# TensorE side jobs of an attention and expert kernel, issued whole or in two halves in neighbouring steps

## The edit

The side jobs named in `IN_HALVES`, when they stand at steps 21 to 171, are issued on PE in two parts: the first half of the tiles one step earlier (after that step's own side jobs and ahead of its scores), the second half at the step of the table. The signal to DVE comes after the second half, so DVE's own instructions stay as they are. Several table entries move: most jobs of a query block one or two steps later, and the expert weight turns from consecutive steps to every second step.

```diff
 for _w in range(EARLY_W, W_GROUPS):
-    at_step(FIRST_STEP[2 * NG + 1 + (_w - EARLY_W) // 4] + 5 + (_w - EARLY_W) % 4, "expert_weights", _w)
+    at_step(FIRST_STEP[2 * NG + 1 + (_w - EARLY_W) // 4] + (6 if _w < EARLY_W + 4 else 8) + 2 * ((_w - EARLY_W) % 4),
+            "expert_weights", _w)
...
-        _when = (*(_first[NG] + 4 + k for k in range(NORM_PARTS)), _first[NG + 1] + 3, _first[NG + 1] + 4, _first[NG + 1] + 5,
-                 _first[NG + 2] + 3, _first[NG + 2] + 4, _first[NG + 3] + 2, _first[NG + 3] + 3, _first[NG + 3] + 5, _first[NG + 3] + 7)
+        _when = (*(_first[NG] + 4 + k for k in range(NORM_PARTS)), _first[NG + 1] + 4, _first[NG + 1] + 5, _first[NG + 1] + 6,
+                 _first[NG + 2] + 4, _first[NG + 2] + 6, _first[NG + 3] + 2, _first[NG + 3] + 3, _first[NG + 3] + 6, _first[NG + 3] + 8)
...
+IN_HALVES = ("q_operand", "expert_weights", "project", "x2_turn", "logits", "gates_turn", "b2_add")
+HALVED = {w: n for n in range(FIRST_STEP[NG] + 1, N_STEPS) for w in SIDE.get(n, ()) if w[0] in IN_HALVES}
+FIRST_HALF = {}
+for _w, _n in HALVED.items():
+    FIRST_HALF.setdefault(_n - 1, []).append(_w)
...
             def side(what, a):
-                if (what, a) in MISC_USE and what != "gates_turn" and MISC_USE[what, a] > 1:
+                job(what, a, first=(what, a) not in HALVED, last=True)
+
+            def job(what, a, first, last):
+                tiles = range(0 if first else TB // 2, TB if last else TB // 2)
+                if first and (what, a) in MISC_USE and MISC_USE[what, a] > 1:
                     pe.wait_ge(misc_read, MISC_USE[what, a] - 1)
...
                 if what == "expert_weights":
                     pe.wait_ge(w_in[a % STAGED], 16 * (a // STAGED + 1))
-                    for f in range(FT):
+                    for f in tiles:
                         ins = turn(misc4[:, f, :], raw[:, a % STAGED, f, :], identf[:])
-                    ins.then_inc(misc_filled, 1)
+                    if last:
+                        ins.then_inc(misc_filled, 1)
                 if what == "q_operand":
                     j, g = UNITS[a]
                     pe.wait_ge(q_ready, j + 1)
-                    for c in range(2):
+                    for c in range(0 if first else 1, 2 if last else 1):
...
                     side(what, a)
+                for what, a in FIRST_HALF.get(n, ()):
+                    job(what, a, first=True, last=False)
                 if n < N_STEPS:
                     scores(n)
```

More of the change, by code:

```diff
@@ L969, in side @@
                     pe.wait_ge(attnT_ready, NORM_PARTS * (a + 1))
-                    for i in range(TB):
+                    for i in tiles:
                         ins = nc.tensor.matmul(misc4[:, i, :], attnT[:, P * i:P * i + P], wo_sb[:], start=True, stop=True)
-                    ins.then_inc(misc_filled, 1)
+                    if last:
+                        ins.then_inc(misc_filled, 1)
                 if what == "x2_turn":
                     pe.wait_ge(xn2_ready, a + 1)
-                    for i in range(TB):
+                    for i in tiles:
                         ins = turn(misc4[:, i, :], xn[:, a % 2, i, :], identf[:])
-                    ins.then_inc(misc_filled, 1)
+                    if last:
+                        ins.then_inc(misc_filled, 1)
                 if what == "logits":
-                    for i in range(TB):
+                    for i in tiles:
                         t = TB * a + i
@@ L982, in side @@
                                                start=True, stop=True)
-                    ins.then_inc(misc_filled, 1)
+                    if last:
+                        ins.then_inc(misc_filled, 1)
                 if what == "gates_turn":
                     pe.wait_ge(gates_ready, a + 1)
-                    pe.wait_ge(misc_read, MISC_USE[what, a] - 1)
-                    for i in range(TB):
+                    for i in tiles:
                         ins = turn(misc[0:E, P * i:P * i + P], gates[:, i, :], identf[:])
-                    ins.then_inc(misc_filled, 1)
+                    if last:
+                        ins.then_inc(misc_filled, 1)
                 if what == "b2_add":
-                    for i in range(TB):
+                    for i in tiles:
                         ins = nc.tensor.matmul(misc4[:, i, :], gT[:, P * i:P * i + P], b2_sb[:], start=True, stop=True)
-                    ins.then_inc(misc_filled, 1)
+                    if last:
+                        ins.then_inc(misc_filled, 1)
                 if what == "y_turn":
                     pe.wait_ge(y_ready, (E - 1) * (a + 1))
-                    for i in range(TB):
+                    for i in tiles:
                         ins = turn(misc4[:, i, :], y_acc[:, a % 2, P * i:P * i + P], identf[:])
-                    ins.then_inc(misc_filled, 1)
+                    if last:
+                        ins.then_inc(misc_filled, 1)
             pe.wait_ge(kop_ready, NT)
```

## The computation

```python
x = x + _L0_attn_ref(_layernorm(x), Wq, bq, Wk, Wv, bv, Wo, bo)
x = x + _L0_ffn_ref(_layernorm(x), gate_w, w1, b1, w2, b2)

# attention: scores = q k / sqrt(8), masked
attn = jax.nn.softmax(jnp.where(allowed, scores, neg), axis=-1)
out = jnp.einsum('bhqk,bkhd->bqhd', attn, v).reshape(B, T, D) @ Wo + bo

# experts
probs = jax.nn.softmax(jnp.einsum('bsd,ed->bse', x, gate_w), axis=-1)
topk_probs, topk_idx = jax.lax.top_k(probs, 2)
h = jax.nn.gelu(jnp.einsum('bsd,fed,bske->bskf', x, w1, oh) + jnp.take(b1, topk_idx, axis=0))
y = jnp.einsum('bskf,def,bske->bskd', h, w2, oh) + jnp.take(b2, topk_idx, axis=0)
out = jnp.sum(y * topk_probs[..., None], axis=-2)
```

## The kernel as it stood

| | before |
|---|---|
| time, median of 3 runs | 546.75 us (546.3 to 547.05) |
| the profiled execution's own time | 549.15 us |
| its span | 547.3 us |
| PE busy | 489.4 us (89%) |
| ACT busy | 446.1 us (82%) |
| DVE busy | 321.3 us (59%) |
| mean granted TensorE clock | 0.98 |
| chain that ended last, by engine | PE 43%, ACT 23%, issue 9%, DVE 5%, POOL 3% |
| exponentials (L501), x316 | 270.4 us busy, 31.1 us idle before them, 30.5 us of it until scores (L1036) |

### Profiler output for the unedited kernel

The page is one execution under the profiler, slowest core; times in us unless marked ns, Lnnn a source line. Parts: engine busy times, 40 slices in busy tenths (PEclk is TensorE's granted clock), DMA queues, the critical chain, the costliest instruction groups (busy, mean ns, idle before and its releaser), DMA issues.

```text
span 547.3 us, 8941 instructions
## 1 busy us (share of the span) xinstructions
PE 489.4 (89%) x3410; PEld 252.1 (46%) x3410; DVE 321.3 (59%) x703; ACT 446.1 (82%) x553; POOL 54.1 (10%) x53
## 2 busy tenths in 40 slices
PE   1965779799999999999999999998999899999995
PEld 1864222222322232321212222376788788888884
DVE  6787594665724564423232124289976776666665
ACT  1557579689899988999999999986788778787883
POOL 4110300000000006000001300393000000000000
PEclk9989599899999999999999999999999999999999
DMA  7502010000000200000000300011112111211210
GB/s 208 155 15 65 0 21 18 4 11 11 13 11 5 63 12 1 13 5 8 3 7 2 68 1 12 0 30 38 41 56 60 38 44 41 73 53 44 64 52 19
DMA packets 17740, 18.98 MB, mean 35 GB/s; under 512 B 2256, under 2 KB 11392, under 8 KB 17568
## 3 DMA queue, kind: packets, MB, share of 16 engines
q1 hardware_dynamic: 17696, 18.39, 12.3%
HBM read 15.17 MB, written 1.11 MB: 30 GB/s over the span
## 4 chain that ended last, share of the span: by engine, by line
PE 43%; ACT 23%; issue 9%; DVE 5%; POOL 3%; SPq 1%; DMA 0%; ACTq 0%; DVEq 0%
ACT probs L501 20%; PE pv L1091 13%; PE ring L1074 12%; PE pv L1053 8%; PE ring L1036 4%; POOL w_parts L432 2%; PE misc L881 2%; DVE probs L850 2%; ACT h_sb L513 1%; POOL w_parts L430 1%; ACT h_hi L518 1%; SPq L356 1%; PE misc L992 1%; PE misc L971 1%; PE misc L981 1%
## 5 line engine op out<-in xcount | busy, mean ns | idle before, releaser
L501 ACT ACTIVATE probs<-ring 128x1024 f32<-128x1024 f32 (+10 forms) x316 | 270.4, 1011 | 31.1 <-PE ring L1036 30.5
L1053 PE MATMUL pv<-probs,v_op 128*32 128x512 f32 (+11 forms) x1376 | 162.4, 545 | 10.5 <-DVE probs L850 10.0
L1036 PE MATMUL ring<-q_op,k_op 64*128 64x512 bf16 (+11 forms) x688 | 108.2, 353 | 14.3 <-ACT probs L501 7.0
L513 ACT ACTIVATE h_sb<-ring,b1T 128x512 f32<-128x512 f32 x128 | 80.9, 683 | 34.9 <-PE ring L1074 29.5
L875 DVE TENSOR_TENSOR h_lo<-h_sb,h_hi 128x1024 fp32r<-128x1024 f32 x64 | 79.9, 1257 | 37.9 <-ACT h_hi L518 37.9
L850 DVE TENSOR_TENSOR probs<-probs,mask 128x400 f32<-128x400 f32 (+11 forms) x76 | 50.6, 691 | 82.4 <-ACT probs L501 82.1
L1036 PEld LDWEIGHTS ring<-q_op,k_op 64*128 64x128 bf16 x688 | 27.3, 94 | 146.3 <-ACT probs L501 121.3
L1074 PE MATMUL ring<-x_parts,w_parts 128*128 128x512 f32 x384 | 92.5, 390 | 0.0
L1091 PE MATMUL pv<-h_hi,w_parts 128*128 128x512 f32 x248 | 83.6, 398 | 4.8 <-issue 3.3
L1074 PEld LDWEIGHTS ring<-x_parts,w_parts 128*128 128x128 f32 x384 | 71.9, 188 | 15.9 <-issue 1.0
L518 ACT CAST h_hi<-h_sb 128x1024 fp32r<-128x1024 f32 x64 | 67.2, 1051 | 2.0
(11 more groups left out here) (127 smaller groups left out, 331.9 us busy)
## 6 DMA issues: line engine op xcount, KB each, us to landing
gb<-gates_dram SPq DMA_DIRECT2D x32, 256.0 KB, 3.2
raw<-in_L_ffn_w_dram SPq DMA_DIRECT2D x16, 256.0 KB, 2.9
sums<-o_sb SPq DMA_DIRECT2D x128, 16.0 KB
x_sb<-_attn_hidden_states_dram SPq DMA_DIRECT2D x4, 256.0 KB, 4.1
limrow<-limit_dram SPq DMA_DIRECT2D x1, 1024.0 KB, 10.0
out_dram<-x_sb SPq DMA_DIRECT2D x4, 256.0 KB, 2.4
wqkv<-in_L_attn_Wq_dram SPq DMA_DIRECT2D x1, 64.0 KB, 3.5
wqkv<-in_L_attn_Wk_dram SPq DMA_DIRECT2D x1, 64.0 KB, 3.3
```

Source lines behind the costliest of these rows:

```text
L501: nc.scalar.activation(to, of, ACT.Exp).then_inc(ring_drained, 1)
L513: ins = nc.scalar.activation(h_sb[:, m % 2, f, :], ring[:, s % 3, k, :], ACT.Gelu_apprx_tanh, bias=b1T[:, FT * (m % E) + f:FT * (m % E) + ...
L1036: ins = nc.tensor.matmul(to, k_op[rows, 2 * g + c, P * kt:P * kt + P], q_op[rows, u % 2, c, c0:QB], start=True, stop=True, tile_position=( ...
L1053: ins = nc.tensor.matmul(pv[32 * k:32 * k + 32, c0:QB], v_op[:, kt, col:col + 32], probs[:, n % 3, k, c0:QB], start=(kt == 0), stop=(kt == ...
```

## Timing with the edit

The kernel needs nearly the same time, 0.28% more.

| | before | after |
|---|---|---|
| time, median of 19 runs each | 547.75 us | 549.03 us |
| ratio after to before | | 1.0028, 95% interval 1.0016 to 1.0040 |
| the profiled execution's own time | 549.15 us | 548.88 us |
| its span | 547.3 us | 547.1 us |
| PE busy | 489.4 us | 491.6 us |

What follows compares the result with a forecast made beforehand. From about 88 us to the attention's end, ACT's exponentials were taken to set the pace, PE close behind. Gaps removed, 3.5 us, less 0.6 us in masked steps, gave about 2.9 us faster: 543.9 us, range 541.8 to 546.9 us.

Steps and rivals of the forecast that it cites:

- PE has 0.4 us to spare in full-width steps: Attention, full-width steps: between values products without a side job PE takes 1.54 us, ACT 1.94 us, leaving PE 0.4 us.
- about 3.5 of the 4.0 us of gaps there will go: Attention, full-width steps: ACT's short waits for scores total 4.0 us; the change was expected to remove about 3.5 us.
- The 17 gaps in full-width steps: ACT's waits counted in full-width attention steps, 0.18 to 0.39 us each, 4.0 us together, the projection's 0.20 us among them.
- Half of a turn costs 0.29 us: Full-width steps: a whole weight turn adds 0.58 us, half about 0.29 us, so PE's 1.83 us fits under ACT's 1.94.
- The masked steps cost 0.3 us in each of the two units with weight turns: Weight turns moved into masked diagonal steps, partly hidden in PE's mask wait, cost 0.3 us per unit, 0.6 us in all.
- The long gaps come from the masked steps: Long ACT gaps, as 1.14 us at a unit's start, come from diagonal steps where values wait for DVE; they stay.
- a word on the weight copies: Masked diagonal steps: DVE's copies of 0.69 us stand between masks; counted within the 0.3 us per unit.
- The expert stage should keep its length: Expert stage, after the attention: no instruction is added, so its length was expected to stay unchanged.
- the other side: Diagonal-step turns delay two units 1.5 us each, 0.58 us halves still cost ACT; about 548 us; slower by over 0.2%: 0.11.

## Afterwards

### Why the prediction was wrong

The prediction was 543.9 us, faster by 2.9 us; the kernel became slower by 1.5 us (0.9 to 2.2). Of the distance from 543.9 to the 549.03 us measured, 1.0 us lies in the starting point: the kernel before took 546.75 us over the three runs that the prediction had, and 547.75 us over 19. Units are the 16 passes of the attention, four for each query block, counted from 0; PE is TensorE, ACT ScalarE, DVE VectorE.

**The main cause.** Without the cut into halves there is no slowdown: with the new step table and every job whole the kernel took 546.80 us, ratio 0.9984 to before (0.9970 to 0.9997), against 1.0028 with the halves. Over units 5 to 15 of the attention the moved steps by themselves gain 0.63 us, and the cut, made on top of them, loses 1.66 us, together the 1.03 us by which these units grew. (Halves at the old steps were not run, so what the cut would cost there isn't known.) The largest single item is one first half: the turn of the second query block's gates, done within the third block's attention. It is issued one step earlier than the whole job and waits there 1.27 us for DVE, ahead of that step's scores, and its unit grew from 22.03 to 23.29 us. With only the gates' turns whole again that unit took 22.16 us. It needed a second condition, for before the change the whole turn stood at that same step and found its gates ready: the new table also moved GpSimd's split of expert weights beside DVE's routing, where four gate instructions took 1.89 us in place of 0.87. With that GpSimd work held back, halves kept, the unit took 21.96 us. For this wait either repair is enough. The second item of the cut is the weight turns, of which many halves stand in masked steps: with these alone whole again, the two units that have them took 1.08 us less. Against both stand small gains of the halves elsewhere, about 0.5 us over the other units. The balance of the moved steps, too, holds a loss, 0.96 us in the first block's normalisation, which is told below.

**"PE has 0.4 us to spare in full-width steps, and about 3.5 of the 4.0 us of gaps there will go."** Right in its kind and nearly in size. The 17 gaps in full-width steps became 5, of 0.23, 0.23, 0.19, 0.20 and 0.20 us, 1.05 us together, so about 2.9 us went (the new gap of 0.76 us at the gates is counted apart). Three of the 17, 0.58 us, were starts of units in the last block, which stayed in every kernel. But the halves had little part in the gain. With the table alone 8 such gaps of 0.19 to 0.20 us were left, 1.6 us together. So moving the steps removed 2.4 us: about 1.2 us by putting the weight turns at every second step, so that PE catches up between them, and about 1.2 us by putting the logits two steps behind the turn of the normalised rows in place of one (three gaps of 0.39 us). The cut removed only some 0.5 us.

**"Half of a turn costs 0.29 us."** Mis-sized: it costs 0.37 us, 0.74 us for two halves against 0.59 us for the whole. In a full-width step this still fits, with a PE period of 1.90 us against ACT's 1.94 us. The same shows in the projection, which held up the scores by 1.09 us whole and 0.65 us per half, and in the query operand's turn, 0.55 us whole and 0.33 us per half. Each cut job adds 0.1 to 0.2 us of PE time, which is hidden where ACT sets the pace and not elsewhere.

**"The masked steps cost 0.3 us in each of the two units with weight turns."** Too small. Unit 9 lost its gaps of 0.90 us in full-width steps and yet took 23.03 us against 22.95, so the masked steps took back about 1.0 us; with whole jobs at the same steps it took 22.50 us with one gap of 0.20 us left, so they took back only 0.25 us. Unit 10 lost gaps of 0.93 us and gained 0.80 us, so the two units paid 1.1 us and not 0.6; before the change GpSimd's split ran beside unit 10's masks, which the prediction hadn't seen, and how much of the unit's gain is due to that wasn't tested alone.

**"The long gaps come from the masked steps, in which values wait for DVE. They stay."** Not all did, since what DVE has to do there had moved: the gap near the end of unit 5 grew from 0.68 to 1.49 us, and the one at the start of unit 10 fell from 1.14 to 0.69 us.

**What the prediction left out is the step that failed.** It priced the change as PE work against ACT's pace, took DVE and GpSimd as they were, except for a word on the weight copies, and so put at nothing what a moved job waits for and what it makes others wait for. Over units 5 to 15 it was off by 3.9 us (forecast 2.9 us less, measured 1.03 us more): 1.26 us in the unit with the gates' turn, 0.96 us in the first block's normalisation, 0.6 us in gaps that stayed, 0.5 us in the masked steps of the weight turns, and the rest in small items. Two things that the table moves are not PE work. The first block's projection, and with it DVE's normalisation, a chain of 4.5 us, came one step later in a unit of only nine steps, where DVE's masks stand behind it: the second mask began 13.07 us into the unit in place of 11.35. That unit grew from 15.06 to 16.02 us, and with these jobs one step back it took 15.07 us. And GpSimd's split moved by being tied to the last weight turn. With that split held back, the first block's projection and normalisation one step back and all other halves kept, the kernel took 546.15 us, ratio 0.9981 (0.9965 to 0.9996): the gain was there, 1.26 us of it in units 5 to 15, and was given back by these two.

**"The expert stage should keep its length."** In its instructions it did. In the profile after it took 196.04 us against 194.77 us, and 195.93 and 196.01 us in two others; in the other four it took 194.8 to 194.9 us. The three long ones are those with a stretch at a lower clock, told in the last section. Whether the halves make it likelier isn't shown; together with unit 4, which varies with the clock, it can hold the 0.5 us between the 1.03 us found in the units and the 1.5 us of the whole.

For the other side the prediction had named weight turns in masked steps, at 1.5 us in each of two units, and halves of the projection's size that still cost ACT 0.18 us, with a time of about 548 us. The first was one of the causes, at 1.0 and 0.1 us; the second was not seen. That its time lay near the measured one is luck, as the two largest items, the wait for the gates and the normalisation, were not in it.

### What to carry to other kernels

A side job in an in-order queue is cheap only if its inputs are ready: a first half that is issued one step ahead of the whole job waits one step earlier, in front of work that has nothing to do with it (1.27 us here). When steps are moved, list for every engine what moves with them (here DVE's 4.5 us chain and GpSimd's split), and look at what each will then stand ahead of or run beside. Splitting should be tried last: in this kernel spacing the jobs took away 2.4 of the 4.0 us of gaps without adding PE time, the cut only 0.5 us more at 0.1 to 0.2 us of PE time per job; and jobs are best kept out of steps where the matrix engine itself sets the pace. Whole jobs at the new steps with the first block's normalisation one step back were not run; an estimate from the unit times is 245.0 us for units 5 to 15 (246.08 less the 1.07 us of unit 5), against 245.45 us for the best kernel measured, which has the halves.

### What the runs showed of the hardware

The granted clock of TensorE fell to 1.2 GHz just after pauses of 1.65, 1.8 and 2.07 us, but not in every execution. In unit 4 PE stands still for 1.8 us in all eight profiles, and in seven of them the clock then fell; the eighth kept a granted clock of 1.00 and took 16.80 us for the unit in place of 17.18 to 17.66. In every profile PE stands still for about 2 us at one place in the expert stage, and in three of the eight the clock then fell. The changed kernel's timeline, 364.5 to 385 us:

```profile
371.26 0.47 PE L1110 MATMUL pv<-h_hi,w_parts 128*128 128x512 f32 x1 [2.07 <-issue]
...
373.52 0.63 PE L1110 MATMUL pv<-h_lo,w_parts 128*128 128x512 f32 x1
...
377.35 1.27 ACT L521 ACTIVATE h_sb<-ring,b1T 128x512 f32<-128x512 f32 x2 [4.81 <-PE ring L1093]
```

A matmul of 512 columns took 0.63 us at the lower of the two levels (1.2 GHz) against 0.39 us at 2.4 GHz; the granted clock from 371.05 to 375.05 us was 0.65 on average, and ACT's wait there was 4.81 us against 3.15 us before. The expert stage was 1.3 us longer there than in the profile before, where the clock did not fall. The pause of 1.65 us in unit 5, which the new table made from one of 0.84 us, was followed by the lower clock in one of the five profiles that have it, where the unit took 17.33 us in place of 16.02.

GpSimd slows DVE even in tiny instructions: a cast of 32 elements a partition went from 0.18 to 0.61 us.
